# Another order of rotations, inverse sums and value projections in the first iteration of a two-layer attention kernel

### What is the reference?

```python
q = (query @ wq).reshape(bs, s, 32, 128).transpose(0, 2, 1, 3)
k = (key @ wk).reshape(bs, s, 8, 128).transpose(0, 2, 1, 3)
v = (value @ wv).reshape(bs, s, 8, 128).transpose(0, 2, 1, 3)
q, k = _rope(q), _rope(k)          # x*cos + concat(-x2, x1)*sin
scores = jnp.einsum('bhgqd,bhkd->bhgqk', qg, k) / jnp.sqrt(128.0)
w = jax.nn.softmax(jnp.where(mask, scores, -1e9), axis=-1)
out = jnp.einsum('bhgqk,bhkd->bhgqd', w, v) ... @ wo
```

### What does the change do?

Three things change, all in the first iteration of the first attention or ahead of it. Ahead of the loop, ScalarE rounds all of the rows 4 to 7 before the first half of the keys is rounded, and takes the rotations half by half; VectorE splits the rows 5 to 7 before the low part of the first keys; the weight item QB is rounded and split after all four rotations, and TensorE no longer waits for it before the loop. In heads 0 to 2 of the first iteration, the sum of the first half's rotation (A) stands ahead of the second half's exponentials and inverse sum, and its high and low part (H) directly behind them. In heads 0 and 1, the value projection `own` moves behind the first of the two turnings; in head 2, all four products PV stand ahead of the second half's rotation sum.

```diff
--- before.py
+++ after.py
@@ -73,23 +73,24 @@
         head = s[0] + m[0] + late + low + e[0]
         start = head + q[0] + s[1] + m[1] + n[0] + d[0]
         ends = e[1] + n[1]
+        rotated = a[0] + e[1] + n[1] + h[0]
         if j == 0:
             if opening:
-                return start + ends + q[1] + d[1] + a[0] + own[0] + h[0] + a[1] + h[1] + item["QA"] + end
+                return start + rotated + q[1] + d[1] + a[1] + h[1] + item["QA"] + t[0] + own[0] + t[1]
             return (item["O1"] + start + pv1[0] + pv1[1] + ends + q[1] + d[1] + a[0] + pv1[2] + pv1[3] + h[0] + a[1]
                     + o1[0] + added(o1[0:1]) + h[1] + o1[1] + added(o1[1:2]) + o1[2] + o1[3] + item["QA"] + end)
         if j == 1:
             if opening:
-                return start + ends + q[1] + d[1] + a[0] + own[1] + h[0] + a[1] + h[1] + item["KV"] + end
+                return start + rotated + q[1] + d[1] + a[1] + h[1] + item["KV"] + t[0] + own[1] + t[1]
             return (item["KV"] + start + w[0] + w[1] + ends + q[1] + d[1] + a[0] + o1[4] + added(o1[4:5]) + h[0]
                     + a[1] + o1[5] + added(o1[5:6]) + h[1] + o1[6] + o1[7] + end)
         if j == 2:
             pv = tagged("PV", 0, 4)
             if opening:
-                before, between = w[0] + w[1] + ends, pv[0] + pv[1]
+                before = w[0] + w[1] + rotated + q[1] + d[1] + pv[0] + pv[1] + pv[2] + pv[3] + a[1]
             else:
-                before, between = pv[0] + pv[1] + ends, []
-            return (item["O0"] + start + before + q[1] + d[1] + between + a[0] + pv[2] + pv[3] + h[0] + a[1]
+                before = pv[0] + pv[1] + ends + q[1] + d[1] + a[0] + pv[2] + pv[3] + h[0] + a[1]
+            return (item["O0"] + start + before
                     + o0[0] + added(o0[0:1]) + h[1] + o0[1] + added(o0[1:2]) + o0[2] + o0[3] + end)
         if closing:
             return (head + o0[4] + o0[5] + s[1] + m[1] + n[0] + added(o0[4:6]) + ends + o0[6] + o0[7] + added(o0[6:8])
@@ -798,15 +799,14 @@
             roots(0, 1)
             evacuate(L0, None, L0.first[0])
             evacuate(L0, None, L0.first[1])
-            rows_high(0, range(4, 5))
+            rows_high(0, range(4, B))
             rope_high(L0, None, L0.first[0])
-            rows_high(0, range(5, B))
+            evacuate(L0, None, L0.first[2])
             rope_high(L0, None, L0.first[1])
-            evacuate(L0, None, L0.first[2])
+            rope_high(L0, None, L0.first[2])
+            evacuate(L0, None, L0.first[3])
+            rope_high(L0, None, L0.first[3])
             early(L0, "QB")
-            evacuate(L0, None, L0.first[3])
-            rope_high(L0, None, L0.first[2])
-            rope_high(L0, None, L0.first[3])
             attention(L0)
 
 
@@ -1122,8 +1122,8 @@
                     pe.wait_ge(y_lo, 3 * B)
                     project(layer, None, layer.opening[7])
 
-                pe.wait_ge(w_ready, layer.loop_item)
                 if layer is L1:
+                    pe.wait_ge(w_ready, layer.loop_item)
                     pe.wait_ge(ring_freed, layer.loop_ring)
 
                 def quarters_ready(i):
@@ -1609,9 +1609,9 @@
                 rope_cos(L0, None, unit)
             lower(0, 4)
             rope_add(L0, None, L0.first[0])
-            rope_low(L0, None, L0.first[0])
             for b in range(5, B):
                 lower(0, b)
+            rope_low(L0, None, L0.first[0])
             rope_add(L0, None, L0.first[1])
             rope_low(L0, None, L0.first[1])
             for unit in L0.first[2:]:
@@ -1906,8 +1906,8 @@
             for unit in L0.first[:2]:
                 rope_sin_of(L0, None, unit)
             rope_sin_of(L0, None, L0.first[2])
+            rope_sin_of(L0, None, L0.first[3])
             early(L0, "QB")
-            rope_sin_of(L0, None, L0.first[3])
             attention(L0)
             def ffn_item(name):
                 n = FFN_ITEM + FFN_ITEMS.index(name)
```

### Where does the old version spend its time?

One profiled execution on the slowest core, in us unless ns is written; L12 is line 12 of the kernel. 1 busy time (PEld: TensorE's weight loads), 2 busy tenths in 40 slices (PEclk: granted clock), 3 DMA queues, 4 the chain that ended last, 5 costly groups with the idle time before them and its releaser, 6 DMA issues.

```text
span 1638.3 us, 26353 instructions
## 1 busy us (share of the span) xinstructions
PE 1578.5 (96%) x8810; PEld 1362.3 (83%) x8810; DVE 1161.1 (71%) x2015; ACT 833.0 (51%) x2150; POOL 648.0 (40%) x435
## 2 busy tenths in 40 slices
PE   4899999999999998999999999999999999999987
PEld 3788888888888887887988898889888888889874
DVE  7778787788888888986556555655566556665677
ACT  5656566665756554425444444445444534453442
POOL 3434454444544435645242423333332323242423
PEclk9899999999999999999999999999999999999997
DMA  5101011010101002102111101010101011111001
GB/s 186 48 27 40 26 51 38 26 38 26 51 26 38 26 14 71 45 1 78 41 43 39 53 29 54 27 54 27 54 29 53 29 52 39 43 42 40 26 1 52
DMA packets 27142, 68.97 MB, mean 42 GB/s; under 512 B 4224, under 2 KB 9920, under 8 KB 27104
## 3 DMA queue, kind: packets, MB, share of 16 engines
q1 hardware_dynamic: 26816, 68.29, 12.4%
q10 hardware_dynamic: 288, 0.20, 0.0%
HBM read 66.37 MB, written 2.10 MB: 42 GB/s over the span
## 4 chain that ended last, share of the span: by engine, by line
PE 56%; DVE 3%; POOL 1%; ACT 1%; issue 0%; DVEq 0%
PE ring L942 21%; PE ring L969 11%; PE ring L957 11%; PE scores L997 2%; PE ring L1045 2%; PE turned L1025 2%; PE ring L1218 1%; PE scores L999 1%; PE ring L1047 1%; PE scores L1201 1%; PE turned L1201 1%; PE ring L1201 1%; PE ring L1300 0%; PE ring L1244 0%; POOL xs L1924 0%
## 5 line engine op out<-in xcount | busy, mean ns | idle before, releaser
L734 ACT ACTIVATE probs<-probs,nmax 128x128 f32<-128x128 f32 x512 | 199.6, 391 | 338.5 <-DVE nmax L1502 338.4
L969 PE MATMUL ring<-wO_hi,PVO 128*128 128x512 f32 x1024 | 327.1, 393 | 0.0
L1862 POOL TENSOR_TENSOR probs<-probs,rsum 128x512 f32<-128x512 f32 x128 | 133.4, 1042 | 471.4 <-DVE rsum L1512 428.7
L969 PEld LDWEIGHTS ring<-wO_hi,PVO 128*128 128x128 f32 x1024 | 193.1, 189 | 42.8
L1518 DVE TENSOR_TENSOR xs<-ring,xs 128x512 f32<-128x512 f32 x256 | 171.9, 686 | 64.0 <-PE ring L969 62.6
L969 PE MATMUL ring<-wO_lo,PVO 128*128 128x512 f32 x512 | 200.1, 391 | 0.0
L1857 POOL TENSOR_TENSOR rot<-rot,table 128x512 f32<-128x512 f32 x80 | 104.0, 1304 | 116.6 <-ACT rot L708 115.6
L957 PE MATMUL ring<-wKV_hi,cT_hi 128*128 128x256 f32 x512 | 148.6, 290 | 0.0
L957 PE MATMUL ring<-wKV_hi,cT_lo 128*128 128x256 f32 x512 | 144.8, 283 | 0.0
L957 PE MATMUL ring<-wKV_lo,cT_hi 128*128 128x256 f32 x512 | 144.7, 283 | 0.0
L997 PE MATMUL scores<-KT,QT_hi 128*128 128x256 f32 x512 | 129.4, 330 | 11.5 <-DVE QT_lo L1471 8.2
(11 more groups left out here) (266 smaller groups left out, 4191.5 us busy)
## 6 DMA issues: line engine op xcount, KB each, us to landing
raw<-in_stream SPq DMA_DIRECT2D x111, 512.0 KB, 3.3
xs<-in_x SPq DMA_DIRECT2D x2, 1024.0 KB, 9.0
table<-in_position_bias SPq DMA_DIRECT2D x32, 64.0 KB, 1.7
out<-xs SPq DMA_DIRECT2D x8, 256.0 KB, 2.1
rot<-in_ctx_t SPq DMA_DIRECT2D x1, 512.0 KB, 7.5
prod<-in_ctx_t SPq DMA_DIRECT2D x1, 512.0 KB, 8.3
neg<-in_ctx_t SPq DMA_DIRECT2D x1, 512.0 KB, 8.8
raw<-in_ctx_t SPq DMA_DIRECT2D x1, 512.0 KB, 9.3
```

The lines of the kernel that those rows point to most:

```text
L734: ins = act.activation(p, p, ACT.Exp, bias=nmax[:, u, t:t + 1], accum_out=ssum[:, u, t:t + 1])
L969: mm = pe.matmul(bank[:], OT[a][:, h, b * S:(b + 1) * S], W["O"][e][:, h * D:(h + 1) * D], start=(h == 0 and k == 0), stop=(h == 1 and k = ...
L1862: pool.tensor_tensor(p, p, rsum[:, u, :].rearrange("p (b a) -> p b a", a=1).to_broadcast([128, 4, S]), ALU.mult).then_inc(p_ready, 1)
```

### What were the times without the change?

| What | Before |
|---|---|
| median of 3 runs | 1639.47 us (1639.39 to 1639.65) |
| profiled execution: own time, span | 1640.59 us, 1638.3 us |
| TensorE matmul busy | 1578.5 us, 96% of the span |
| VectorE busy | 1161.1 us, 71% |
| ScalarE, GpSimd busy | 833.0 us, 51%; 648.0 us, 40% |
| TensorE busy from 30 to 40 us | 4.57 us of 10 |
| TensorE busy from 90 to 100 us | 10.00 us of 10 |
| mean granted TensorE clock | 0.985 |

### What did the forecast say?

From 29 to 80 us, in layer 0's first iteration, TensorE was taken to count but starve, and to be full from 90 us, so early gains reach the end: 3.9 + 2.0 + 0.6 = 6.5 us, giving 1633.0 us (1629.5 to 1636.8).

### Did it help?

Run time stayed within half a per cent, down by 0.14%.

| What | Before | Changed |
|---|---|---|
| median of 22 runs each, taken together | 1639.84 us | 1638.25 us (1636.56 to 1641.58) |
| ratio to before, 95% interval | | 0.9986 (0.998 to 0.9992) |
| span of the profiled execution | 1638.3 us | 1636.7 us |
| mean granted TensorE clock | 0.985 | 0.987 |

The change makes the kernel faster by 0.14%, between 0.08% and 0.2%: 1.6 us by the medians. The forecast was 6.5 us. The clock of the table is that of the profiled executions.

The account below looks back on a forecast made before the run.

Parts of the forecast that it names:

- the opening: Ahead of head 0's scores: rotation sum falls from 2.83 to about 0.7 us, scores start near 37.7 us, 3.9 us gained.
- heads 0 and 1: First iteration: next head's low part comes sooner, 2 us of waiting saved against about 1 us new; 1 us per head.
- the clock: TensorE's granted clock, 0.67 from 40 to 50 us after long idle: shorter idle may return some, counted as 0.6 us.
- The feared loss: First mask and maximum: QB's split stalls VectorE by 2.4 us, early turnings wait longer, gain spent again, ending at 1640.5 us.

### Why was the prediction right in direction and wrong in size?

The forecast was 1633.0 us, 6.5 us less than before, out of 3.9 us from the opening, 2 us from heads 0 and 1 of the first iteration, and 0.6 us from the clock, with a range from 1629.5 to 1636.8 us. The changed kernel takes 1638.25 us against 1639.84, a ratio of 0.9986 (0.998 to 0.9992): faster, but outside the range.

**Main cause.** All of the gain that can be shown comes from the edits ahead of the loop: with these alone the kernel took 1637.36 us (ratio 0.9981, 0.9972 to 0.999), with the new token order of the heads alone 1640.45 us (1.0004, 0.9995 to 1.0013). So the 2 us of the heads are not there, and what the opening gains shrinks from 3.41 us at the first scores to 2.14 us at the first maximum behind them.

**The opening: mechanism right, place of measurement wrong.** It was forecast that the first queries' rotation sum would fall from 2.83 to about 0.7 us once the split of the weights QB was moved away, and that the scores would start 3.9 us sooner. The sum takes 0.69 us and the scores start 3.41 us sooner, at 38.16 us. But the forecast took this as time gained. The scores' reader, VectorE's mask, starts only at 42.71 us, when they had ended at 40.14 us (the last of the matmuls starts at 39.83 and takes 0.31). VectorE first ends the rotation of the second half of the queries and builds the mask table, as its timeline in the changed kernel shows:

```profile
41.38 0.69 DVE L1471 TENSOR_TENSOR QT_lo<-prod,QT_hi 128x512 fp32r<-128x512 f32 x1 [0.70 <-ACT QT_hi L717]
41.99 0.69 DVE L1622 TENSOR_SCALAR neg<-neg 128x1024 f32<-128x1024 f32 x1
42.71 0.69 DVE L1495 TENSOR_TENSOR probs<-scores,neg 128x512 f32<-128x512 f32 x1
43.44 0.69 DVE L1500 TENSOR_TENSOR probs<-scores,probs 128x512 f32<-128x512 f32 x1
44.16 0.69 DVE L1502 TENSOR_REDUCE nmax<-probs 128x4 f32<-128x512 f32 x1
```

The same places in the kernel before, with the first maximum of head 1 as well:

```profile
44.85 0.69 DVE L1495 TENSOR_TENSOR probs<-scores,neg 128x512 f32<-128x512 f32 x1
...
46.30 0.69 DVE L1502 TENSOR_REDUCE nmax<-probs 128x4 f32<-128x512 f32 x1
...
60.45 0.69 DVE L1502 TENSOR_REDUCE nmax<-probs 128x4 f32<-128x512 f32 x1
```

Before, the mask started 1.33 us after the end of the first scores (44.85 against 43.21 + 0.31 = 43.52 us); now it starts 2.57 us after it. The maximum comes at 44.16 instead of 46.30 us, and TensorE waits 0.60 us for the second of the mask's sums, a wait that did not exist. The lead that the heads inherit is 2.14 us. The second half's rotation, behind which the mask stands, began hardly sooner than before: ScalarE's copy starts at 37.41 us (37.71 before), 1.29 us after its projection had ended (35.72 + 0.40 = 36.12 us), because it stands behind the rounding of the first half, which starts at 36.76 us. That this order costs the rest of the lead is read from the rows; no run here changed it. ScalarE in the changed kernel:

```profile
36.76 0.63 ACT L717 ACTIVATE QT_hi<-prod 128x512 fp32r<-128x512 f32 x1 [2.15 <-DVE prod L1462]
37.41 0.59 ACT L708 ACTIVATE rot<-ring 64x512 f32<-64x512 f32 x1
```

**Heads 0 and 1: the step that failed.** Forecast: the low part of the next queries comes sooner, the wait for it (2.01 and 2.26 us) goes, a wait of 1 us for the normalised half comes, so 1 us per head remains. The low part did come sooner (51.35 instead of 56.41 us) and its waits went. But the new wait is 1.97 us in either head, and masks and a ring bank add 0.44 and 0.73 us. The waits of the kernel before, then those of the changed one:

```profile
57.15 0.39 PE L997 MATMUL scores<-KT,QT_hi 128*128 128x256 f32 x1 [2.01 <-DVE QT_lo L1471]
70.64 0.58 PE L997 MATMUL scores<-KT,QT_hi 128*128 128x256 f32 x1 [2.26 <-DVE QT_lo L1471]
```

```profile
50.16 0.66 PE L1025 MATMUL turned<-ident,probs 128*128 128x128 f32 x4 [1.97 <-POOL probs L1862]
58.10 0.36 PE L997 MATMUL scores<-KT,QT_hi 128*128 128x256 f32 x1 [0.44 <-DVE probs L1500]
63.99 0.66 PE L1025 MATMUL turned<-ident,probs 128*128 128x128 f32 x4 [1.97 <-POOL probs L1862]
```

Two things were wrong.

First, the 1 us was read off head 0 of the kernel before, and it holds nowhere else. With the new order the first turning starts 6.0 us after the head's first maximum, in heads 0 and 1 alike: 50.16 - 44.16 and 63.99 - 57.99 in the changed kernel, 52.32 - 46.30 and 66.14 - 60.15 with the new token order alone. In between lie exponentials and a copy on ScalarE, and then a rotation product and the normalisation on GpSimd. What differs is when TensorE's projection ahead of the turning ends: in head 0 of the kernel before 5.25 us after the maximum (51.55 - 46.30), in both heads of the changed kernel 4.04 us after it (48.20 - 44.16, 62.03 - 57.99), and in head 1 with the new order alone 4.02 us (64.17 - 60.15). So the wait is 2 us, except in head 0 with the old opening, where the new order alone shows 0.84 us. There TensorE was late itself: its granted clock was 0.67 from 40 to 50 us, and the changed kernel has 0.92. The terms of the sum were not independent.

Second, a wait of TensorE that goes does not bring the next head sooner. With the value projection put back ahead of the turnings, the wait of 1.97 us in head 0 became one of 0.56 us at the second turning, the wait for the next mask grew from 0.44 to 1.68 us, the first maximum of head 1 came 13.84 us after that of head 0, against 13.83 us with the whole change, and the kernel took 1638.26 us, the same. When the next head starts is set by the round of VectorE, ScalarE and GpSimd from one first maximum to the next. From head 0 to head 1 this round took 60.45 - 46.30 = 14.15 us before and takes 57.99 - 44.16 = 13.83 us now; it took 13.48 us with the edits ahead of the loop alone and 13.85 us with the new token order alone. So the order that was to save 1 us in this head saved 0.30 us with the old opening and cost 0.35 us with the new one. Rotating half by half puts the second half's copy behind the first half's rounding, so the two rotations stand one behind the other. In the changed kernel, by ScalarE, then VectorE:

```profile
50.69 0.63 ACT L717 ACTIVATE QT_hi<-prod 128x512 fp32r<-128x512 f32 x1 [1.25 <-DVE prod L1462]
51.35 0.60 ACT L708 ACTIVATE rot<-ring 64x512 f32<-64x512 f32 x1
51.95 0.59 ACT L709 ACTIVATE rot<-ring 64x512 f32<-64x512 f32 x1
54.67 0.63 ACT L717 ACTIVATE QT_hi<-prod 128x512 fp32r<-128x512 f32 x1 [2.13 <-DVE prod L1462]
```

```profile
49.14 1.51 DVE L1462 TENSOR_TENSOR prod<-prod,rot 128x512 f32<-128x512 f32 x1 [0.66 <-POOL rot L1857]
...
51.35 1.05 DVE L1471 TENSOR_TENSOR QT_lo<-prod,QT_hi 128x512 fp32r<-128x512 f32 x1 [0.61 <-ACT QT_hi L717]
52.58 0.69 DVE L1451 TENSOR_TENSOR prod<-ring,table 128x512 f32<-128x512 f32 x1 [0.17 <-ACT rot L709]
53.95 0.69 DVE L1462 TENSOR_TENSOR prod<-prod,rot 128x512 f32<-128x512 f32 x1 [0.68 <-POOL rot L1857]
55.34 0.69 DVE L1471 TENSOR_TENSOR QT_lo<-prod,QT_hi 128x512 fp32r<-128x512 f32 x1 [0.70 <-ACT QT_hi L717]
55.95 0.68 DVE L1565 COPY rows<-ring 128x512 f32<-128x512 f32 x1
56.55 0.68 DVE L1495 TENSOR_TENSOR probs<-scores,neg 128x512 f32<-128x512 f32 x1
...
57.99 0.69 DVE L1502 TENSOR_REDUCE nmax<-probs 128x4 f32<-128x512 f32 x1
```

The projection of the second half had ended at 48.20 us, its copy starts at 51.35, and the mask of the next head comes only at 56.55, 1.67 us after its scores had ended (54.88). With that copy moved ahead of the rounding, the round took 58.19 - 44.98 = 13.21 us, 0.62 us less, so this order is a part of it. The kernel then took 1638.09 us, which these runs cannot tell from 1638.25: the wait for the normalised half stayed at 1.98 and 1.84 us, and another of 0.91 us came. Several chains of nearly equal length seem to run through these heads, and no single reordering that was tried shortened them all. Which of them would have to be shortened together was not tried.

**The clock.** Up to head 3 it gave little in the two profiled executions: the lead of 2.01 us there is 1.83 us of idle time saved (7.79 + 4.82 - 5.15 - 5.63) and 0.18 us of shorter work. Both kernels run part of the heads at half clock; in the changed one it meets a value projection that takes 4.59 us from 64.40 us on, against 2.90 us before. Later in the span the places of the half-clock stretches differ between the two executions, and the lead moves from 1.95 to 0.33 and back to 1.50 us, where the change touches nothing.

Over all executions the clock weighs more than two traces show. Of the 22 of the changed kernel, the twelve with a mean granted clock of 0.989 to 0.991 took 1636.56 to 1638.32 us, the five with 0.984 to 0.986 took 1638.95 to 1641.58 us. The 33 of the kernel before all lie between 0.983 and 0.988. So a part of the measured gain may be clock, and a gain from it as large as the 0.6 us forecast, or larger, is not excluded. Held against executions of the same clock, the edits ahead of the loop alone beat the whole change at each of the four values that both have: by 1.65 us in the mean at 0.986, and by 1.60, 1.59 and 1.46 us at 0.987, 0.988 and 0.989, with no overlap. Read so, the new token order costs about 1.5 us on top of the new opening and gets some of it back through the clock. This is a comparison of runs timed apart; no run held the clock fixed, so it is not shown.

**The feared loss did not come.** The strongest way to the other side was that QB's split on GpSimd, now beside the first mask and maximum, would stall VectorE by 2.4 us, and that the early turnings would wait longer than the queries did. The split ran there from 42.38 us for 2.55 us, and the mask's two sums and the maximum beside it took 0.69 us each, as before. The turnings came near it: with the mask's 0.44 us, 2.41 us of waiting against 2.01 in head 0, and 1.97 us against 2.26 in head 1.

### What carries over to other kernels?

Count a gain where the last reader of the result starts, not where TensorE starts: 3.41 us sooner at the scores were 2.14 us at the maximum, since the reader had other work ahead of it. When two edits of one change meet in the same round of engines, work out the waits of the second with the times that the first leaves, and look at the length of the whole round (here from maximum to maximum) before counting a wait of TensorE as gain; a wait that vanishes at one place may be slack and come back at the next. Where the granted clock of every execution is on record, compare executions of equal clock too: medians mix the two.

### What did the runs show of the hardware?

VectorE's slowing beside GpSimd depends on where its operands lie. The rotation sum, with both inputs in SBUF, took 2.83 us beside the weight split before, 1.51 us beside the normalisation now, and 0.69 us alone; sums with one input in PSUM, and the maximum with its single input in SBUF, took 0.69 us beside the split. The Trainium skill, page "SBUF — State Buffer", section "Who interferes with whom", says that a VectorE instruction with two SBUF inputs contends with a GpSimd instruction that reads SBUF, and that one with at most one such input, outside the two-port modes, does not. The trace agrees: 2.83 and 1.51 us against 0.69.

A wait of TensorE of about 2 us is sometimes followed by a stretch at 1.2 GHz and sometimes not. In the changed kernel TensorE waits 1.97 us from 48.19 and again from 62.02 us on. The granted clock from 45 to 60 us is 1.00, and from 64 to 69 us 0.66, where matmuls of 128x512 take 0.63 us instead of 0.39:

```profile
45.00:60.00 15.00, 12.60 (x68) 10.25 (x68) 11.47 (x18) 10.04 (x32) 7.00 (x5) 1.00 0.14 41
...
64.00:69.00 5.00, 5.00 (x18) 3.95 (x19) 3.01 (x5) 2.33 (x4) 2.32 (x2) 0.66 0.02 3
```

So a clock term of half a microsecond in a sum of this kind is a guess about one execution; the executions of the changed kernel spread over 5 us (1636.56 to 1641.58).
